# Macaron block on eight cores: another static order of the attentions, dummy matmuls in more places, the rotation table gathered once

## The chip, the cores and the metric
The program runs on the 8 cores of one Trainium2 chip, all with the same instructions. Four batches of 512 tokens are spread over them, one batch to each pair of cores, and each core holds all weights. The metric is the device time of the slowest core, in microseconds.

## The reference
On a batch of 512 tokens of 128 numbers, in this order (ln is a layer norm without gain):
```python
x = x + 0.5 * ffn(ln(x))           # causal latent attention (16 heads of 8) + 8 experts, top 2
x = x + attn(ln(x))                # full attention, 16 heads of 8
x = x + 0.5 * ffn(ln(x))           # second time, same weights
x = x + 0.5 * mosa(ln(x))          # 8 experts choose tokens, rotation, attention among them
x = x + additive(ln(x))            # 4 layers of additive attention + MLP
x = x + 0.5 * mosa(ln(x))          # second time, same weights
```
In `mosa` each expert takes its 64 best tokens; queries and keys of a chosen token are rotated with the cosines and sines of its position:
```python
sin, cos = jnp.sin(ang), jnp.cos(ang)          # 32 angles of the position
x1, x2 = x[..., :half], x[..., half:]
concatenate([x1 * cos - x2 * sin, x2 * cos + x1 * sin])
```

## The kernel before
The program is a row of parts; each part gives every engine its own in-order list. In order: `setup`, `attention` (mla1, causal), `experts` (moe1), `attention` (att, full), `attention` (mla2, causal), `experts` (moe2), `mosa` (mosa1), `additive` (four layers), `mosa` (mosa2).

**`attention`.** 16 heads are worked in 8 pairs, and the values' products in 4 groups of two pairs. Tokens are 4 tiles of 128. Each pair p passes through these steps:
- `turn_max` (TensorE, L826): queries and keys of the pair are transposed in bank 0; `turn_max_out` (ScalarE, L661 and L671) copies them out in three pieces.
- `max` (L855 on TensorE, 8 per pair; L759 or L762 on VectorE): scores of one query tile and head, of which VectorE takes the maximum of each row. In the causal case the four tiles are 512, 384, 256 and 128 keys wide. Three banks are used in turn.
- `max_rows` (GpSimd, L586 to L592): the maxima are split in three bf16 parts and put beside the queries, four steps one behind the other.
- `turn_q` (TensorE, the second turning): the queries are transposed again with these parts; `turn_q_out` (VectorE, L768) copies them out.
- `score` (TensorE, L877; 6 rounds per pair if causal, else 8), then the exponential (ScalarE, L682), and in the causal case `select` (GpSimd, L603). Three banks are used in turn, in the causal case for the second turnings too.
- `av` (TensorE, L890), one for each of the four key tiles of a group of four heads, then `av_out`, `o` and `o_out`.

No engine chooses its order at run time. A list `timed` gives every step a due time in slots; pair p's first maximum is due at slot 8p. The list is sorted once, and each engine takes its own steps in that order. The due times are constants in the code, the same for both kinds but for a few.

**Dummies.** `keep_clock` (L133) issues matmuls of a blank tile into a bank that nobody reads.

**`experts`.** After the transposes or products of the mosa values, TensorE turns h in two halves, makes the router's logits (L1218), and then for 8 experts `up` (L1226) and `down` (L1241).

**`mosa`.** VectorE finds the 64 best tokens of each expert in 8 rounds (L1499, L1501), then ranks them; TensorE turns the ranks (L1600), VectorE makes one-hots, with which TensorE gathers the tokens (L1623) and the rotation table (L1632, bank 1 into `turn`, 128 x 2 x 256). The table `rope` has the columns cos, cos, sin, sin, 32 each. Then come the projections (L1648), and VectorE's rotation (L1532 to L1536).

**`additive`.** In each layer TensorE makes `tails` (L2454), then the product with the token weights (L2466), and later the MLP (L2494, L2528). In layers 0 to 2 TensorE also folds the weights of the next layer between these; in the last there is none.


## Time and profile before
| | us |
|---|---|
| median of 3 timed runs | 464.19 |
| the three runs | 464.19, 455.56, 464.21 |
| profiled execution, device time | 455.31 |
| its span on core 3, the slowest | 453.5 |
| spans of the 8 cores | 444.9 to 453.5 |
| TensorE busy in the span | 407.2 (90%) |
| VectorE busy | 280.9 (62%) |
| ScalarE busy | 228.2 (50%) |
| GpSimd busy | 168.2 (37%) |

The times in the rows are microseconds from the start of core 3's span. On that axis mla1 lasts to about 71 us, moe1 to 108, att to 181, mla2 to 240, moe2 to 276, mosa1 to 320, the additive block to 408, mosa2 to the end. Busy time of TensorE holds the latency of a matmul behind its last column, so a busy TensorE need not be full. PEclk is the clock that TensorE was granted, as a share of 2.4 GHz.

### The profile page before, as it was taken

Reading aid. Unit: us, or ns where it says so; the run is one execution under the profiler, and the core shown is the slowest. Engines: PE = TensorE matmul, PEld = TensorE weight load, DVE = VectorE, ACT = ScalarE, POOL = GpSimd, SP = SyncE. Lnnn points to the kernel's source line nnn. Section 1 sums busy time; section 2 is a strip of 40 time slices with the busy share of each in tenths; the row PEclk is TensorE's granted clock in tenths of the full one; section 3 lists DMA queues with packets and bytes.
Section 4 is the critical chain, followed back from the end, with each engine's and each line's share of the span. In section 5 each row is a group of like instructions: output and inputs, shape, how many; then the busy total and the mean of one; then the engine's idle time right before and its main releaser. Section 6 shows DMA issues by size and latency. Waiting matters only on the chain.

```text
span 453.5 us, 8850 instructions; the slowest of 8 cores (444.9 to 453.5 us)
## 1 busy us (share of the span) xinstructions
PE 407.2 (90%) x2987; PEld 251.2 (55%) x2987; DVE 280.9 (62%) x1069; ACT 228.2 (50%) x500; POOL 168.2 (37%) x428
## 2 busy tenths in 40 slices
PE   7878888999889999878889999998899999988797
PEld 3534335677323323534435777776687878673275
DVE  5787724227888761887725237944757585828933
ACT  1588764335488865588763325334363636351131
POOL 5284563431531020384563003501545352636100
PEclk9999998899999999999998999999999999989999
DMA  5750000000000000000001770000000000000000
GB/s 113 195 161 2 1 1 1 0 2 1 2 0 1 1 2 0 1 0 4 1 1 18 231 219 3 1 3 1 1 0 2 2 1 1 1 1 0 1 1 25
DMA packets 13948, 11.38 MB, mean 25 GB/s; under 512 B 1288, under 2 KB 12880, under 8 KB 13904
## 3 DMA queue, kind: packets, MB, share of 16 engines
q1 hardware_dynamic: 13216, 10.50, 8.3%
q8 instruction: 24, 0.39, 0.4%
q10 hardware_dynamic: 688, 0.33, 0.3%
q14 instruction: 20, 0.16, 0.1%
HBM read 10.56 MB, written 0.26 MB: 24 GB/s over the span
## 4 chain that ended last, share of the span: by engine, by line
PE 59%; DVE 19%; ACT 11%; issue 4%; POOL 4%; DMA 1%; POOLq 1%; DVEq 0%; ACTq 0%
PE bank L1226 7%; PE bank L890 7%; PE bank L1241 6%; PE bank L133 4%; PE bank L877 4%; PE bank L2494 4%; DVE att_rowmax L762 3%; ACT mla_probs L682 3%; PE bank L855 3%; PE bank L2528 3%; DVE mosa_work L1501 3%; ACT attn_kT L671 3%; PE bank L826 3%; DVE mosa_best L1499 2%; DVE masked L759 2%
## 5 line engine op out<-in xcount | busy, mean ns | idle before, releaser
L759 DVE CUSTOM_DVE_ANT_0 masked<-bank,mask_wide 128x512 bf16<-128x512 f32 (+3 forms) x128 | 57.4, 488 | 18.4 <-PE bank L855 17.2
L133 PE MATMUL bank<-blank 128*128 128x512 bf16 x209 | 56.9, 383 | 4.1 <-DVE mosa_work L1501 3.3
L682 ACT ACTIVATE mla_probs<-bank 128x512 f32<-128x512 f32 (+1 forms) x96 | 47.2, 530 | 19.6 <-PE bank L877 18.7
L762 DVE TENSOR_REDUCE att_rowmax<-bank 128x1 f32<-128x512 f32 x64 | 40.5, 683 | 8.0 <-PE bank L855 8.0
L682 ACT ACTIVATE att_probs<-bank 128x512 f32<-128x512 f32 x64 | 35.2, 616 | 11.1 <-PE bank L877 10.9
L855 PE MATMUL bank<-attn_kT,mla_qT_max 128*128 128x512 bf16 (+3 forms) x128 | 35.7, 302 | 2.9 <-DVE mla_rowmax L759 1.3
L877 PE MATMUL bank<-mla_qT,attn_kT 128*128 128x512 bf16 (+3 forms) x128 | 31.6, 301 | 5.6 <-ACT mla_probs L682 5.1
L603 POOL TENSOR_SCALAR_AFFINE_SELECT mla_probs<-mla_probs 128x128 f32<-128x128 f32 (+1 forms) x96 | 30.0, 330 | 17.0 <-ACT mla_probs L682 16.0
L1241 PEld LDWEIGHTS bank<-expert_w,moe_hidden 128*128 128x128 f32 x256 | 30.8, 192 | 6.8 <-issue 6.6
L1226 PE MATMUL bank<-moe_hT,expert_w 128*128 128x512 f32 x64 | 34.5, 674 | 0.0
L1119 ACT ACTIVATE moe_hidden<-bank 128x512 f32<-128x512 f32 x32 | 17.4, 595 | 33.3 <-PE bank L1226 33.3
L1176 DVE SCALAR_TENSOR_TENSOR y<-bank,moe_gates,y 128x128 f32<-128x128 f32 x48 | 13.5, 344 | 32.6 <-PE bank L1241 32.6
L133 PEld LDWEIGHTS bank<-blank 128*128 128x128 bf16 x209 | 18.9, 102 | 22.3 <-DVE mosa_work L1501 7.3
L1241 PE MATMUL bank<-expert_w,moe_hidden 128*128 128x128 f32 x256 | 30.8, 275 | 0.0
L826 PE MATMUL bank<-identb,attn_q_parts 128*128 128x128 bf16 x192 | 18.7, 220 | 8.2 <-POOL attn_q_parts L592 6.4
L855 PE MATMUL bank<-attn_kT,att_qT_max 128*128 128x512 bf16 x64 | 23.7, 381 | 2.3 <-DVE att_rowmax L762 1.7
L671 ACT COPY attn_kT<-bank 64x512 bf16<-64x512 bf16 x42 | 24.3, 579 | 0.3
L877 PE MATMUL bank<-att_qT,attn_kT 128*128 128x512 bf16 x64 | 23.8, 383 | 0.6 <-ACT att_probs L682 0.3
L890 PE MATMUL bank<-mla_probs,attn_v_ones 128*32 128x512 f32 (+3 forms) x256 | 22.2, 442 | 0.9 <-POOL mla_probs L603 0.9
L826 PEld LDWEIGHTS bank<-identb,attn_q_parts 128*128 128x128 bf16 x192 | 13.1, 97 | 17.0 <-POOL attn_q_parts L592 12.7
L855 PEld LDWEIGHTS bank<-attn_kT,mla_qT_max 128*128 128x128 bf16 x128 | 12.2, 97 | 18.6 <-issue 8.8
L877 PEld LDWEIGHTS bank<-mla_qT,attn_kT 128*128 128x128 bf16 x128 | 11.6, 97 | 17.8 <-ACT mla_probs L682 12.7
(416 smaller groups left out, 862.4 us busy)
## 6 DMA issues: line engine op xcount, KB each, us to landing
mosa_w_qkv<-in_L_ffn_Wqkv SPq DMA_DIRECT2D x1, 1536.0 KB
expert_w<-in_L_ffn_w SPq DMA_DIRECT2D x1, 1024.0 KB, 9.3
add_wp<-in_L_attn_Wp SPq DMA_DIRECT2D x4, 256.0 KB, 5.8
add_w<-in_L_attn_W SPq DMA_DIRECT2D x4, 256.0 KB, 7.8
add_w<-in_L_attn_W SPq DMA_DIRECT2D x1, 1024.0 KB, 8.7
mosa_w_out<-in_L_ffn_Wo SPq DMA_DIRECT2D x1, 512.0 KB
add_wqk<-in_L_attn_Wq SPq DMA_DIRECT2D x1, 512.0 KB, 4.7
add_wqk<-in_L_attn_Wk SPq DMA_DIRECT2D x1, 512.0 KB, 5.8
```

The lines of the kernel that those rows point to most:

```text
L133: pe.matmul(bank[:, :], k.blank[:, 0:P], k.blank[:, :], start=True, stop=True)
L603: pool.affine_select(out=own, in_=own, compare_op=ALU.is_ge, fill=0.0, base=0, pattern=[[0, len(kts)], [1, P]], channel_multiplier=-1).the ...
L671: ins = act.copy(kT[own, p % KEY_BUFS, i - 1, :], TK[own, :])
L682: act.activation(probs[:, g % 2, 2 * (p % 2) + j, at[kt]:at[kt] + w], s2_bank("score", p, r)[:, 0:w], ACT.Exp).then_inc(probs_sb.sem, 1)
L759: dve.tensor_tensor_reduce(k.masked[:, n % 4, 0:keys(t)], S1[n % 3][:, 0:keys(t)], k.mask_wide[:, N - keys(t):N], 1.0, NEG, ALU.add, ALU.m ...
L762: dve.tensor_reduce(row, S1[n % 3][:, 0:keys(t)], AX.X, ALU.max).then_inc(max_read.sem, 1)
L826: ins = pe.transpose(dst[:, P * t:P * t + P], parts[:, t, 2 * p:2 * p + 2, :].rearrange("p h s -> p (h s)"), k.identb[:, :])
L855: ins = pe.matmul(S1[n % 3][:, 0:keys(t)], qT_max[:, p % QUERY_BUFS, P * t:P * t + P], kT[:, p % KEY_BUFS, j, 0:keys(t)], start=True, stop ...
L877: ins = pe.matmul(out[:, col:col + w], kT[:, p % KEY_BUFS, j, P * kt:P * kt + P], qT[:, buf, p % 2, q_from(kt):N], start=True, stop=True)
L890: ins = pe.matmul(AV[32 * j:32 * j + 32, q_from(kt):N], v_ones[:, kt, 4 * g + j, :], probs[:, g % 2, j, at[kt]:at[kt] + w], start=kt == ke ...
L1226: ins = pe.matmul(hid_bank(e, c)[:, :], w1[:, e, P * c:P * c + P], hT[:, :], start=True, stop=True)
L1241: ins = pe.matmul(dst, hidden[:, e % 2, c, P * t:P * t + P], w2[:, e, c, :], start=c == 0, stop=c == CH - 1)
```

## The change
The due times of the attention's steps are given anew, for the causal and the full kind apart. In the causal kind the second turning moves from 10.9 to 12.9 slots behind the pair's first maximum, the scores from 13.8 to 16.8 (pair 0: 12.8), and first turnings from at most 10.3 to at most 13.8 slots ahead. In the full kind the second turning moves from 10.9 to 11.5, scores of pair 0 from 13.8 to 13.2, first turnings from 10.3 to 9.0 ahead with copies 0.5 instead of 0.8 apart. The four value products of a group are given slots 1.0 (causal) or 0.9 (full) further apart each. Dummies are added at eight places, in `experts`, `mosa` and `additive`. In `mosa` the rotation table is gathered as one block of 64 columns (cos, sin) instead of two (cos, cos and sin, sin), 24 matmuls instead of 48, and VectorE instead of ScalarE copies it out, in eight copies that put each half where it was.
```diff
--- before.py
+++ after.py
@@ -454,27 +454,40 @@
 
 
 
-        timed, START = [], 13.8
+        if causal:
+            first_score, score, turn_ahead, out_behind, out_step, turn_q = 12.8, 16.8, 13.8, 1.0, 0.8, 12.9
+            max_behind, q_out = 0, 1.0
+            av, last_av, av_step, av_out, turn_o = 3.5, 3.0, 1.0, 3.2, 6.8
+        else:
+            first_score, score, turn_ahead, out_behind, out_step, turn_q = 13.2, 13.8, 9.0, 0.4, 0.5, 11.5
+            max_behind, q_out = 0.1, 0.4
+            av, last_av, av_step, av_out, turn_o = 2.6, 2.4, 0.9, 3.0, 6.6
+        timed = []
         for p in range(PAIRS):
             first = 8 * p
-            turning = 14.5 if p == 3 else max(first - 10.3, -2 + 4.5 * p)
+            turning = max(first - turn_ahead, -2 + 4.5 * p)
             timed.append((turning, ("turn_max", p)))
-            timed += [(turning + 1 + 0.8 * i, ("turn_max_out", p, i)) for i in range(3)]
-            timed += [(first + 2 * i + j, ("max", p, i, j)) for i in range(NT) for j in range(2)]
-            timed += [(first + 7.1, ("max_rows", p)), (first + 10.9, ("turn_q", p)), (first + (11.9 if p else 10.95), ("turn_q_out", p))]
+            timed += [(turning + out_behind + out_step * i, ("turn_max_out", p, i)) for i in range(3)]
+            timed += [(first + max_behind + 2 * t + j, ("max", p, t, j)) for t in range(NT) for j in range(2)]
+            timed.append((first + 7.1, ("max_rows", p)))
+            timed += [(first + turn_q, ("turn_q", p)), (first + turn_q + q_out, ("turn_q_out", p))] if p else [
+                (10.9, ("turn_q", 0)), (10.95, ("turn_q_out", 0))]
             if p < len(HEAD_GROUPS) - 2:
                 timed.append((first + 7.2, ("place", p + 2)))
-            timed += [(first + START + r * 8 / R, ("score", p, r)) for r in range(R)]
-            timed += [(first + START + (r + 1) * 8 / R, ("select", p, r)) for r in range(R)]
+            scores = first + (score if p else first_score)
+            timed += [(scores + r * 8 / R, ("score", p, r)) for r in range(R)]
+            timed += [(scores + (r + 1) * 8 / R, ("select", p, r)) for r in range(R)]
         for g in range(QUADS):
-            last = 8 * (2 * g + 1) + START
+            last = 8 * (2 * g + 1) + score
             ends = [last + (r + 1) * 8 / R for kt in key_order
                     for r in range(R) if (1, kt) in [c[:2] for c in rounds[r]]]
             final = g == QUADS - 1
-            behind = 2.0 if final and causal else 1.5 if final else 3.0 if causal else 2.3
-            timed += [(e + behind, ("av", g, kt)) for e, kt in zip(ends, key_order)]
-            if not final:
-                timed += [(ends[-1] + 3.7, ("av_out", g)), (ends[-1] + 6.3, ("o", g)), (ends[-1] + 7.5, ("o_out", g))]
+            if final:
+                timed += [(e + last_av, ("av", g, kt)) for e, kt in zip(ends, key_order)]
+            else:
+                timed += [(e + av + av_step * i, ("av", g, kt)) for i, (e, kt) in enumerate(zip(ends, key_order))]
+                done = ends[-1] + 3 * av_step
+                timed += [(done + av_out, ("av_out", g)), (done + turn_o, ("o", g)), (done + turn_o + 1, ("o_out", g))]
         steps = [s for _, s in sorted(timed, key=lambda e: e[0])]
         steps = [("x_turned",), ("qkv",)] + steps + [("end",)]
         in_x = ("x_turned", "turn_max") if causal else ("x_turned", "turn_max", "turn_q")
@@ -1205,13 +1218,16 @@
                               stop=True).then_inc(k.router_ps, 1)
                 if name == "moe1":
                     turn_values(pe, k, VALUES)
+                    keep_clock(pe, k, bank[5], 5)
                 else:
                     join_values(pe, k, VALUES)
+                    keep_clock(pe, k, bank[5], 3)
                 for i in range(HALVES):
                     pe.wait_ge(s_h, i + 1)
                     for t in range(HT):
                         ins = pe.transpose(T[i][:, P * t:P * t + P], h[:, HT * i + t, :], k.ident[:, :])
                     ins.then_inc(s_hps, 1)
+                    keep_clock(pe, k, bank[5], 1)
                 for t in range(NT):
                     if t % HT == 0:
                         pe.wait_ge(s_hsb, t // HT + 1)
@@ -1433,8 +1449,6 @@
                 act.wait_ge(s_xps, 1)
                 act.copy(xg[:, :], XG[:, :]).then_inc(s_xsb, 1)
                 gates(2)
-                act.wait_ge(s_tps, 1)
-                act.copy(turn[:, :, :], both(TURN[:, :])).then_inc(s_tsb, 1)
                 act.wait_ge(s_qkps, 1)
                 act.copy(rest[:, :, :], both(RESTS[:, :])).then_inc(s_restsb, 1)
                 act.wait_ge(s_vps, 1)
@@ -1527,7 +1541,14 @@
 
                 for i in range(3):
                     scatters(i)
-                dve.wait_ge(s_tsb, 1)
+                dve.wait_ge(s_tps, 1)
+                for g in range(2):
+                    first, second = (slice(ROT * g + ROT // 2 * i, ROT * g + ROT // 2 * (i + 1)) for i in range(2))
+                    dve.tensor_copy(turn[first, 0, :], TURN[first, 0:GROUP])
+                    dve.tensor_copy(turn[second, 0, :], TURN[first, 0:GROUP])
+                    dve.tensor_copy(turn[first, 1, :], TURN[second, 0:GROUP])
+                    dve.tensor_copy(turn[second, 1, :], TURN[second, 0:GROUP]).then_inc(s_tsb, 1)
+                dve.wait_ge(s_tsb, 2)
                 dve.wait_ge(s_qkps, 1)
                 dve.tensor_tensor(rot_a[:, :, :], both(TURNS[:, :]), turn[:, 0:1, :].to_broadcast([P, 2, GROUP]), ALU.mult)
                 own(dve.tensor_tensor(rot_b[:, :, :], both(SWAPPED[:, :]), turn[:, 1:2, :].to_broadcast([P, 2, GROUP]),
@@ -1594,7 +1615,7 @@
                     keep_clock(pe, k, bank[2], 7)
                 for r in range(ROUNDS - 2 if make_rot else 0, ROUNDS):
                     pe.wait_ge(steps, round_done[r])
-                    keep_clock(pe, k, bank[2], 4)
+                    keep_clock(pe, k, bank[2], 4 if r < ROUNDS - 1 else 9)
                 pe.wait_ge(s_rkm, 1)
                 for c in range(NT):
                     ins = pe.transpose(RANKT[:, R // 2 * c:R // 2 * (c + 1)].bitcast(BF16), rank[:, P * c:P * c + P],
@@ -1625,14 +1646,13 @@
                 ins.then_inc(s_xps, 1)
                 spread(2)
                 pe.wait_ge(k.rope_made, 4)
-                for s in range(2):
-                    for c in range(NT):
-                        for part in range(3):
-                            for g in range(2):
-                                ins = pe.matmul(TURN[ROT * g:ROT * g + ROT, GROUP * s:GROUP * s + GROUP],
-                                                k.rope_parts[:, part, c, ROT * s:ROT * s + ROT],
-                                                onehot[:, c, GROUP * g:GROUP * g + GROUP],
-                                                start=c + part == 0, stop=c + part == NT + 1)
+                for c in range(NT):
+                    for part in range(3):
+                        for g in range(2):
+                            ins = pe.matmul(TURN[ROT * g:ROT * g + ROT, 0:GROUP],
+                                            k.rope_parts[:, part, c, ROT // 2:ROT // 2 + ROT],
+                                            onehot[:, c, GROUP * g:GROUP * g + GROUP],
+                                            start=c + part == 0, stop=c + part == NT + 1)
                 ins.then_inc(s_tps, 1)
 
                 pe.wait_ge(k.rot_made, 4)
@@ -1653,7 +1673,7 @@
                     ins = pe.matmul(V[half, D * (e // 2):D * (e // 2) + D], xg[:, MK * e:MK * e + MK],
                                     w_qkv[:, e, 2 * D:3 * D], start=True, stop=True)
                 ins.then_inc(s_vps, 1)
-                pe.wait_ge(s_tsb, 1)
+                pe.wait_ge(s_tsb, 2)
                 spread(3)
                 if make_rot:
                     fold_rows(pe, k, SCORES[0], 1)
@@ -2455,12 +2475,12 @@
                                   start=True, stop=True).then_inc(tail_ps.sem, 1)
 
                     if i == 0:
-                        keep_clock(pe, k, bank[5], 3)
+                        keep_clock(pe, k, bank[5], 6)
                     turn_shifted(0)
                     keep_clock(pe, k, bank[5], 1)
                     tails(0)
                     tails(1)
-                    keep_clock(pe, k, bank[5], 2 if i == 0 else 1)
+                    keep_clock(pe, k, bank[5], 3)
                     pe.wait_ge(w_ok.sem, w_ok(i, 1))
                     for t in range(NT):
                         ins = pe.matmul(U, src[:, t, :], weight[:, t:t + 1], start=t == 0, stop=t == NT - 1)
@@ -2508,10 +2528,12 @@
                         pe.wait_ge(ss_ok.sem, ss_ok(i, 3))
                         fold_joined_head(pe, k, JOIN, ahead)
                     else:
-                        keep_clock(pe, k, bank[4], 9)
+                        keep_clock(pe, k, bank[4], 13)
                     turn_normed(0)
                     if ahead < DEPTH:
                         fold_joined_tail(pe, k, JOIN, ahead)
+                    else:
+                        keep_clock(pe, k, bank[4], 3)
                     if i == 0:
                         pe.wait_ge(w.mlp_in, MLP_IN)
                     up(0, range(0, CH // 2))
```

## Rows read from the trace of the kernel before
**Rows 1.** Cores: span and mean granted TensorE clock
```profile
core 2: 444.9 us, clock 1.000
...
core 3: 453.5 us, clock 0.985
...
core 7: 449.3 us, clock 0.996
```
**Rows 2.** Chain that ended last, in order of time: start us, us, what
```profile
76.48 6.42 PE bank L1226 x8
...
84.68 1.72 PE bank L1226 x4
...
245.89 5.23 PE bank L1226 x8
...
379.46 2.65 PE bank L2494 x12
...
400.70 3.79 PE bank L2494 x12
```
**Rows 3.** Windows, core 3: stretch, its us, busy us of PE, PEld, DVE, ACT, POOL, PEclk, DMA
```profile
76.00:78.00 2.00, 2.00 (x5) 1.15 (x5) 1.09 (x11) 0.43 (x2) 0.00 (x0) 0.50 0.00 0
```
**Rows 4.** Windows, as above: a stretch of mla1 and one of att
```profile
30.00:45.00 15.00, 11.81 (x109) 6.12 (x107) 11.31 (x49) 12.60 (x26) 8.07 (x32) 1.00 0.01 2
...
145.00:170.00 25.00, 24.16 (x151) 7.72 (x149) 18.49 (x34) 19.69 (x39) 5.11 (x20) 1.00 0.01 2
```
**Rows 5.** Waits of TensorE in mla1 (two) and att: total us, times, longest
```profile
PE bank L826 <- POOL attn_q_parts L592: 3.2, 5, 1.0
...
PE bank L877 <- ACT mla_probs L682: 2.5, 5, 0.8
...
PE bank L826 <- ACT attn_kT L671: 1.3, 1, 1.3
```
**Rows 6.** Timeline of mla1 (POOL, PE), and two groups of the page's part 5
```profile
31.34 0.21 POOL L586 CAST attn_q_parts<-mla_rowmax 128x8 bf16<-128x8 f32 x1
...
32.50 0.40 PE L826 MATMUL bank<-identb,attn_q_parts 128*128 128x128 bf16 x4 [1.04 <-POOL attn_q_parts L592]
...
L759 DVE CUSTOM_DVE_ANT_0 masked<-bank,mask_wide 128x512 bf16<-128x512 f32 (+3 forms) x128 | 57.4, 488 | 18.4 <-PE bank L855 17.2
...
L682 ACT ACTIVATE mla_probs<-bank 128x512 f32<-128x512 f32 (+1 forms) x96 | 47.2, 530 | 19.6 <-PE bank L877 18.7
```
**Rows 7.** Timeline, TensorE where dummies stand or are added: start, us, what, idle before
```profile
73.78 0.44 PE L1213 MATMUL bank<-ident,moe_h 128*128 128x128 f32 x2 [1.03 <-DVE moe_h L1138]
...
243.60 0.44 PE L1213 MATMUL bank<-ident,moe_h 128*128 128x128 f32 x2 [0.49 <-DVE moe_h L1138]
...
292.87 1.89 PE L133 MATMUL bank<-blank 128*128 128x512 bf16 x8
...
295.12 0.26 PE L1600 MATMUL bank<-identb,mosa_rank 32*128 32x32 bf16 x4 [0.37 <-DVE mosa_rank L1513]
...
347.58 0.38 PE L133 MATMUL bank<-blank 128*128 128x512 bf16 x1
...
347.90 1.05 PE L2466 MATMUL bank<-add_weight,y 128*128 128x1 f32 x8
...
397.77 0.44 PE L2427 MATMUL bank<-ident,add_zn 128*128 128x128 f32 x2 [0.99 <-DVE add_zn L2394]
...
427.29 0.26 PE L1600 MATMUL bank<-identb,mosa_rank 32*128 32x32 bf16 x4 [1.10 <-DVE mosa_rank L1513]
```
**Rows 8.** Chain that ended last, mosa1: gather of the table, projections
```profile
299.90 2.74 PE bank L1632 x48
...
302.64 2.80 PE bank L1648 x96
```
**Rows 9.** Groups by form, VectorE's 64x256 copy; timeline of mosa1, start of the rotation
```profile
L1552 DVE COPY mosa_probsT<-bank 64x256 f32<-64x256 f32 x2 | 0.9, 427 | 1.6 <-PE bank L1688 1.6
...
305.56 0.69 DVE L1532 TENSOR_TENSOR mosa_rot_a<-bank,mosa_turn 128x512 f32<-128x512 f32 x1 [4.25 <-PE bank L1648]
```

## Prediction
> **What bounds the kernel now.** I read the cores first: the slowest, core 3, spans 453.5 us at a mean granted clock of 0.985, core 2 spans 444.9 us at 1.000, and core 7 spans 449.3 us at 0.996 [rows 1]. The kernel ends when its slowest core ends, and cores that lost clock end late. All my sums are made against the profiled execution: span 453.5 us, device time 455.31 us, so 1.8 us lie around the span. One of the three timed runs (455.56) agrees with it; the other two (464.19, 464.21) are 1.9% above, and the median is one of those. A run like these two would come out 8.6 us above my number.
>
> Next the chain of waits. TensorE holds most of it, so I looked for places where the same work takes longer there. Eight first-layer expert matmul pieces take 6.42 us in moe1 and 5.23 us in moe2, where four take 1.72 us later on; twelve pieces of the additive block take 3.79 us in its last layer and 2.65 us in the one before [rows 2]. The window on the first of them says why: TensorE is busy all of its 2 us, but at a granted 0.50, the 1.2 GHz level [rows 3]; the other two carry the same mark, the stretched durations. Ahead of each of these places it had stood idle in small pieces: 1.03, 0.49 and 0.99 us [rows 7].
>
> Then the attentions. In the causal one TensorE is busy 11.81 of 15 us, ScalarE 12.60, VectorE 11.31: nobody is full, so a dependence in the order written out by hand sets the pace. In the full one TensorE is busy 24.16 of 25 us: it is the bound itself [rows 4]. The waits name the dependence: in one causal attention the second turning stands 3.2 us in five pieces for GpSimd's row-maximum parts, and scores stand 2.5 us for ScalarE's exponentials [rows 5]. The longest stall of TensorE for GpSimd is 1.04 us, before the turning at 32.50 us, 1.16 us after the first of GpSimd's four steps began [rows 6]. While it stands there, everything queued behind it (maxima for VectorE, scores for ScalarE) stands too.
>
> **The order in the causal attentions (two of them).** The second turning of pair p moves from 10.9 to 12.9 slots after the pair's first maximum, its scores from 13.8 to 16.8 (pair 0: 12.8). Written out as lists, the old TensorE order has three maxima of the next pair between the last maximum of p and the turning, the new one has five. GpSimd needs about 1.2 us for its four steps. The two added maxima are VectorE's at 0.49 us each on the mean [rows 6], so the turning has about 1 us more of cover, as long as the worst stall. The first turnings go earlier (13.8 slots ahead instead of 10.3), and the values' products, two of which stood back to back, are spread with scores and maxima between. GpSimd's row maxima of pair p stood behind all six selects of pair p - 2; now they stand behind four of them, but these belong to scores that are three slots later. TensorE issues those four scores well ahead of the turning, so this wait should be covered. No instruction is added or lost. What can be won: at most all of 3.2 + 2.5 = 5.7 us; ScalarE's load alone would let each 15 us shrink by 2.4 [rows 4], which leaves room for that. What can be lost: scores start later and one or two more exponentials remain when the maxima are over, at 0.53 us each [rows 6], and nothing else then covers them: 1.0 us. I take the GpSimd stalls whole and a third of ScalarE's: 3.2 + 0.8 = 4.0 us for each causal attention, **-8.0 us** (range -11.4 to +2.0).
>
> **The order in the full attention.** TensorE is full; only holes count. The one large hole is 1.3 us, where a turning waits for ScalarE's key copies of pair 3 [rows 5]. The new order packs these copies 0.5 slots apart instead of 0.8 and puts the turning 0.6 slots later. Three quarters of it should go: **-1.0 us** (range -2.0 to +0.7, the loss again being products behind the last scores).
> The densest stretch, 24.16 of 25 us, is granted 1.00, the 2.4 GHz level [rows 4]; so a denser TensorE costs nothing in my sum. The Trainium skill (TensorE: Matmul & The Clock Gate, Part 1) states that a peak-current limiter holds a whole die at 13/16 of the clock once three of its cores run dense matmuls. No stretch here shows that. By the page the change could bring it on; an estimate from it would make those 24.16 us into 29.7.
>
> **Dummies in clock gaps.** A dummy costs 0.215 us of TensorE (eight take 1.89 us including the drain of the last [rows 7]). Where they fill a hole they cost nothing until the hole is full.
> - moe1: five dummies, 1.08 us, before the h transposes, in a hole of 1.03 us: 0.05. moe2: three, 0.65 us, in a hole of 0.49 us: 0.1. The single ones fall before waits. Together 0.1 to 0.3; I take 0.15.
> - Additive, layers 1 to 3: the dummies ahead of the product with the weights go from 1 to 3. The weights are ready when the single dummy ends: the product starts at 347.90, right behind the dummy of 347.58 [rows 7], and the chain passes through both. So 2 x 0.215 = 0.43 us in each of three layers: **+1.3 us**. In layer 0 they fall beside VectorE's work: 0.
> - Additive, last layer: four more before a turn that had waited 0.99 us [rows 7], three more behind it, before ScalarE's hT copy: 0.
> - mosa, last round of maxima, 4 to 9: five more are 1.08 us. In mosa2 TensorE waited 1.10 us there: 0. In mosa1 it came late, with eight dummies in a row, and waited 0.37 us only [rows 7]; what is over, about 0.55 us, pushes the rank transposes, on which VectorE's one-hots hang: **+0.55 us**.
> Sum +2.0 us (0.15 + 1.3 + 0.55).
>
> What they buy: on core 3's chain 6.42 - 3.44 = 2.98, 5.23 - 3.44 = 1.79 and 3.79 - 2.65 = 1.14 us, 5.9 in all [rows 2]. Another core then ends last: core 7's 449.3 us hold (1 - 0.996) x 449.3 = 1.8 us of lost clock [rows 1], so 447.5 without; 453.5 - 447.5 = 6.0 us bounds the gain. The clock falls on some cores and not on others in the same program, so one fall may stay on one of eight cores: I take 1.0 us off. **-5.0 us** (range -6.0 to 0).
>
> **Rotation gathered once (two mosa blocks).** The gather was 48 matmuls and 2.74 us on the chain, directly followed by the 96 pieces of the projections, 2.80 us [rows 8]. Half go: -1.37 us. The copy of 0.59 us leaves ScalarE, and VectorE gets eight copies of 32 x 256 from PSUM, behind which its rotation products and, through them, the scores are queued. The nearest row is a 64 x 256 copy at 0.427 us; back to back the start of the next hides some of it, so between 0.35 and 0.43 us each, 2.8 to 3.4 us in all. VectorE is free: its third scatter ends at 301.31 us and it then idles 4.25 us [rows 9]. The gather would end at 301.3, the copies at 304.2 to 304.8, the projections at 304.2 instead of 305.5. So VectorE is just in time or up to 0.5 us late. Had it not been idle, the copies would cost their 3 us. I take -1.25 us per block, **-2.5 us** (range -2.7 to -1.5).
>
> **Sum.** 453.5 - 8.0 - 1.0 + 2.0 - 5.0 - 2.5 = 439.0 us of span, + 1.8 = 440.8: I say **441 us**.
>
> **The rivals.**
> - The fillers do not hold the clock, or the clock falls elsewhere as the work shifts: they cost 2.0 and the 5.0 stays. 441 + 5 = 446 us. For it: core 2 kept its clock with the same holes [rows 1], so the holes alone do not decide. Against: all holes of the three places get filled. 0.13.
> - The new order only moves the stall: maxima no longer wait, but ScalarE, with more exponentials left at the end, sets the end of each causal attention. 441 + 8 = 449 us. For it: the tail after the last maximum is a chain of ScalarE, GpSimd and products. Against: 2.5 + 3.2 us of stalls are named in the trace. 0.18.
> - A whole die runs at a lower clock as TensorE gets denser, and the time comes out where the two long runs were: 441 + 8.6 = 450 us. The page of the Trainium skill named above would have it so; for it from the runs is only that two of three were long. 0.07.
> - Slower: GpSimd's row maxima now stand behind four selects of scores that themselves are later. If ScalarE lags by a whole exponential round, maxima, turning and scores wait in a ring in each of the 14 later causal pairs. To pass 464 us, the 23 us from 441 need 1.6 us a pair, more than the worst stall now (1.04). From there it decides; 464 us or more. 0.05.
> - As forecast, 437 to 446 us: 0.50. Better, since every stall of both kinds goes (down to 434): 0.07.
>
> A change of under 2% can't be told from none here: against 455.3 that is 446.2 to 464.4. Faster takes the forecast, the better case and half of the first rival: 0.63. Slower: 0.06. The rest, 0.31, lies within. The range 434 to 451 leaves out the slower case and the far ends, and takes in the long runs of the forecast.
>
> **What would show it.** Granted clock 1.00 in moe1's and moe2's first expert and in the last additive layer, and expert pieces x8 at 3.4 us. In the causal attentions no wait of TensorE for GpSimd's parts over 0.3 us, and the window from first maximum to last product shorter by 4 us. In mosa the gather at 1.4 us for 24 and VectorE's rotation starting under 0.5 us after the projections. In the additive layers three dummies ahead of the product and 0.4 us more each. Wrong it is if ScalarE waits as long as before in the causal attentions, if the clock falls on any core by more than 0.005, or if the second turning still waits for GpSimd.

## Result and profile after

The kernel after took 436.35 us (median of 6 runs), before 464.14 us in the same job; the ratio is 0.958, 95% interval 0.955 to 0.960. A part of the runs, of either kernel, had cores held at a lower granted clock for long stretches (told at the end), and the ratio leaves them out: it compares 436.1 to 436.4 us with 455.5 and 455.6. The profiled execution took 436.29 us with a span of 434.5, 19.0 less than the 453.5 that my sum started from; I had forecast 14.5 less.

The cores, as in [rows 1]:

```profile
core 2: 434.1 us, clock 0.999
core 3: 434.5 us, clock 1.000
...
core 7: 430.7 us, clock 1.000
```

No core is below 0.999 in this execution; in two of the three others that the ratio uses, one core stood at 0.995. The slowest is one of four whose mla1 takes some 3 us longer (63.0 to 63.7 for 60.1 to 60.9); which cores these are, and how many, changes from run to run. Core 3's chain of waits, to be held against [rows 2] and [rows 8] (start, us, what):

```profile
76.58 1.72 PE bank L1242 x4
...
235.97 1.72 PE bank L1242 x4
...
283.61 1.43 PE bank L1652 x24
285.16 3.02 PE bank L1668 x96
...
362.52 2.65 PE bank L2514 x12
...
383.82 2.65 PE bank L2514 x12
```

The twelve pieces of the last layer take what they take one layer earlier (before: 3.79). The gather of the rotation is 24 pieces and 1.43 us for 48 and 2.74. Windows of core 3, columns as in [rows 3]: mla1, att, moe1's first expert, and the additive block's last layer:

```profile
30.00:45.00 15.00, 14.30 (x136) 7.51 (x139) 13.00 (x58) 14.13 (x30) 9.15 (x35) 1.00 0.01 2
140.00:165.00 25.00, 24.08 (x159) 7.75 (x158) 14.71 (x28) 19.77 (x39) 4.25 (x16) 1.00 0.00 1
71.00:73.00 2.00, 2.00 (x6) 0.90 (x5) 1.61 (x17) 1.13 (x2) 0.00 (x0) 1.00 0.00 0
...
385.00:387.00 2.00, 2.00 (x14) 1.79 (x14) 0.00 (x0) 1.97 (x5) 0.50 (x1) 1.00 0.00 0
```

In the same 15 us of mla1 TensorE does 136 pieces where it did 109, and it and ScalarE are now busy 14.3 and 14.1 of 15 us [rows 4]: in this stretch both are close to full. Its waits, for [rows 5]:

```profile
PE bank L868 <- DVE mla_rowmax L772: 0.9, 4, 0.3
PE bank L890 <- ACT mla_probs L695: 0.8, 2, 0.6
...
PE bank L839 <- POOL attn_q_parts L605: 0.5, 1, 0.5
```

GpSimd's 3.2 us fell to 0.5, in one piece, and ScalarE's 2.5 to 0.8. The clearest view of the whole is one that I had not used for the forecast: the time from each stage's first transposes to those of the next, on TensorE's timeline of core 3 (us; mosa2 to the end of the span). The forecast is that of my sum, sorted by stage.

| stage | before | after | change | forecast |
|---|---|---|---|---|
| start | 5.05 | 4.82 | -0.2 | 0 |
| mla1 | 68.73 | 63.66 | -5.1 | -4.0 |
| moe1 | 34.47 | 31.67 | -2.8 | -2.9 |
| att | 72.94 | 70.63 | -2.3 | -1.0 |
| mla2 | 62.41 | 57.10 | -5.3 | -4.0 |
| moe2 | 32.87 | 31.65 | -1.2 | -1.7 |
| mosa1 | 44.07 | 43.75 | -0.3 | -0.7 |
| additive | 88.28 | 87.52 | -0.8 | +0.2 |
| mosa2 | 44.68 | 43.70 | -1.0 | -1.25 |
| taken off for one fall that stays | | | | +0.9 |
| sum | | | -19.0 | -14.5 |

These durations repeat within 0.1 us between cores and chips as long as the granted clock is the same, mla1 apart (60.1 to 63.7 us in this one execution), so one profile of a kernel prices an edit in the other stages to about a tenth of a us. The experiments are read that way.

### The profile page after: what moved, and what is told of

Same layout as the page of the kernel before. It is cut to its first block, busy times and chain, and to the rows that moved or that the text cites. A ratio compares the mean times of both kernels' runs of the same rounds, so it can differ in the third digit from the quotient of the medians.

```text
span 434.5 us, 8846 instructions; the slowest of 8 cores (430.7 to 434.5 us)
## 1 busy us (share of the span) xinstructions
PE 404.1 (93%) x2978; PEld 249.7 (57%) x2978; DVE 286.9 (66%) x1085; ACT 225.4 (52%) x498; POOL 167.9 (39%) x428
## 4 chain that ended last, share of the span: by engine, by line
PE 66%; DVE 15%; ACT 9%; POOL 5%; issue 3%; DMA 1%; DVEq 0%; ACTq 0%; POOLq 0%
PE bank L903 8%; PE bank L133 7%; PE bank L1257 6%; PE bank L1242 5%; PE bank L890 4%; PE bank L868 4%; PE bank L2514 3%; PE bank L2550 3%; DVE att_rowmax L775 3%; ACT mla_probs L695 2%; PE bank L839 2%; PE bank L2474 2%; PE bank L829 2%; PE bank L1733 2%; DVE masked L772 2%
## 5 line engine op out<-in xcount | busy, mean ns | idle before, releaser
L133 PE MATMUL bank<-blank 128*128 128x512 bf16 x248 | 66.5, 383 | 4.1 <-DVE mosa_work L1515 3.3
L133 PEld LDWEIGHTS bank<-blank 128*128 128x128 bf16 x248 | 22.7, 101 | 25.8 <-DVE mosa_work L1515 7.3
L868 PE MATMUL bank<-attn_kT,mla_qT_max 128*128 128x512 bf16 (+3 forms) x128 | 33.5, 302 | 3.3 <-DVE mla_rowmax L772 1.7
L1242 PE MATMUL bank<-moe_hT,expert_w 128*128 128x512 f32 x64 | 29.9, 595 | 0.0
L903 PE MATMUL bank<-mla_probs,attn_v_ones 128*32 128x512 f32 (+3 forms) x256 | 23.1, 444 | 0.6 <-DVE mla_o L790 0.5
```

Of the source, the lines that this page charges most:

```text
L133: pe.matmul(bank[:, :], k.blank[:, 0:P], k.blank[:, :], start=True, stop=True)
L868: ins = pe.matmul(S1[n % 3][:, 0:keys(t)], qT_max[:, p % QUERY_BUFS, P * t:P * t + P], kT[:, p % KEY_BUFS, j, 0:keys(t)], start=True, stop ...
L903: ins = pe.matmul(AV[32 * j:32 * j + 32, q_from(kt):N], v_ones[:, kt, 4 * g + j, :], probs[:, g % 2, j, at[kt]:at[kt] + w], start=kt == ke ...
L1242: ins = pe.matmul(hid_bank(e, c)[:, :], w1[:, e, P * c:P * c + P], hT[:, :], start=True, stop=True)
```

## The experiments

### One part at a time, on the kernel before (e1 to e4)

```diff
# e1: the new slots in the causal attentions only     e2: in the full attention only
-        timed, START = [], 13.8
+        if causal:            # e2: if not causal
+            ... the change's slots
+        else:
+            ... the slots of before
# e3: all new dummies, nothing else     e4: the rotation's gather and copies, nothing else
```

> The kernel before with the new due times in the two causal attentions alone. Theory that the parts add up: the stage times of the whole change show 5.3 and 5.1 us less in mla1 and mla2, so about 10.4 us less in all, 445 us against 455.5, with the clock falls of before still there in some form. Rival, that part of those 10 us comes from the clock or from the other edits: under 8 us less, over 447.5 us. In the trace the wait of TensorE for GpSimd's parts in mla1 should fall from 3.2 us to 0.5 us as it did in the whole change.

> The kernel before with the new due times in the full attention alone. Theory that the parts add up: 2.3 us less, as in the stage times of the whole change, 453.2 us. My term of the prediction said 1.0 us less, 454.5 us. Rival: the full attention gains only beside the other edits, no change.

> The kernel before with the eight places of dummies alone. Theory that they hold the clock: granted clock 0.999 or more on all cores, 5 to 6 us won on the slowest core, 0.7 us lost in additive layers 1 to 3 and 0.55 us in mosa1: 4.3 to 5 us less, about 450.5 us. Rival, that the clock was held by the shifted phase of the work and not by the dummies: at least one core stays under 0.995 and the time is 454 us or more.

> The kernel before with the rotation table gathered once alone. From the chains of the two mosa blocks (0.96 us less each between the token gather and the scores): 1.9 us less, 453.6 us. My term said 2.5 us less, 453.0 us. Rival: the time it saves is given back by the wait for VectorE's eight copies, no change.

On this chip cores 0 to 3 stood at a clock of 0.81 for stretches of 15 us, three or more on every one, in each of these kernels. So I take the slowest of cores 4 to 7 (median of the runs), where the clock was the higher, and the stages of core 5.

| kernel | slowest of cores 4 to 7 | what its stages show |
|---|---|---|
| before | 452.7 | |
| e1, causal order | 441.2 | mla2 62.4 to 57.0; att 72.95 as before |
| e2, full order | 449.8 | att 72.9 to 70.7; mla2 62.5 as before |
| e3, dummies | 450.5 | moe1 31.66 on each of cores 4 to 7; mosa1 44.7 (+0.6); additive 87.85 |
| e4, rotation | 452.1 | mosa1 43.1 (-1.0); falls to 0.50 at 72 to 77 us and in the last layer stay |

The order is worth 11.5 + 2.9 us by the slowest core; by the stages of the first table it is 5.1 + 5.3 + 2.3 = 12.7 of 19.0 us, two thirds of the gain. Each attention's gain is there whole without the rest of the change: my rival that the stall would only move falls. The dummies held the clock in moe1 and in the last layer on all four of these cores; their costs are in the same trace. e3 came out 2.2 us below before, where I expected 4.3 to 5. Two pieces of the difference are on record: its moe2 took 32.5 to 32.8 us for 31.66, at a clock of 0.81 that the dummies do not stop, and the slowest core of before had a clock of 0.987 here (median) for 0.985 on the first chip.

On cores 0 to 3 the dummies brought nothing. The additive block of e3 took 92.8 to 93.3 us there, with a clock of 0.81 in two or three of its four layers and of 0.50 from 397 to 400 us, in its last layer, in spite of the dummies. By the slowest of all eight cores e3's runs took 458.6 to 466.0 us and those of before 457.2 to 468.1, so that on this chip the dummies alone did not shorten the program. My expectation of 0.999 on all cores failed. The rival's two signs came (a core below 0.995, 454 us or more), mostly by the clock of 0.81, which neither of them had foreseen. e4's gain hides in the noise of the falls that it leaves in place, and only the stage prices it.

### Which part of the causal order (e5 to e7), on the kernel after

```diff
# e5: scores and second turnings early again
-            first_score, score, ..., turn_q = 12.8, 16.8, ..., 12.9
+            first_score, score, ..., turn_q = 13.8, 13.8, ..., 10.9
# e6: first turnings late again
-            ... turn_ahead ... = ... 13.8 ...
+            ... turn_ahead ... = ... 10.3 ...
# e7: values' products bunched again
-            av, last_av, av_step, av_out, turn_o = 3.5, 3.0, 1.0, 3.2, 6.8
+            av, last_av, av_step, av_out, turn_o = 3.0, 2.0, 0.0, 3.7, 6.3
```

> The kernel after with one thing put back in the causal order: scores of every pair at 13.8 slots and the second query's turning at 10.9, as before; first turnings and values' products stay new. Each causal attention stage (from its first transposes of x to those of the next stage) took 68.4 and 62.4 us before and takes 60.2 and 57.0 after, the first with about 3 us of its difference in the start-up. Theory A, the later scores: an early score waits for GpSimd's selects, which stand behind its row maxima, and holds all of TensorE's order back; then this kernel gives back at least two thirds of the gain, the second causal stage is 60.6 us or more, and the whole is 443 us or more. Theory B, the spread of the values' products: this kernel keeps most of the gain, the second stage stays below 58.8 us and the whole below 440 us. Control for both: the kernel after, in the same call, 436.3 us.

> The kernel after with the causal order's first turnings at 10.3 slots ahead of their maxima, as before, in place of 13.8. The turnings are late only if the copies on ScalarE and VectorE behind them don't end in time; before, TensorE's waits for those copies were smaller than those for GpSimd. Theory A (the later scores carry the gain): 1 us or less per causal stage given back, the second causal stage at 57.0 to 58.0 us, the whole 436.5 to 438.5 us. Rival: the turnings ahead are what fills the gaps; then 2 us or more per stage, second stage 59 us or more, the whole 440 us or more.

> The kernel after with the causal order's products with the values put back where they were (3.0 slots behind the scores, all tiles' products in one slot, outputs at 3.7 and 6.3). Theory A: the values' products wait for the exponentials of ScalarE, which is busy 14.1 of 15 us in the densest window, so bunching them costs something, but the smaller part: 0.5 to 1.5 us per causal stage, second stage 57.5 to 58.5 us, the whole 437.5 to 439.5 us. Theory B, the spread carries the gain: second stage 60 us or more, the whole 442 us or more.

> The kernel after itself, on the chip of the other three, as their yardstick: 436.3 us with every part's granted clock at 0.999 or above on the undisturbed die, second causal stage 57.0 us, first expert block 31.7 us, second expert block 31.7 us. In the kernel with the old order and the new fillers the second expert block took 32.6 us with a short fall of the clock. If that fall is the chip's, it is here too (32.6 us); if it hangs on what the order of attention does ahead of the block, it isn't (31.7 us).

Measured, with the ratio to before and its interval: the kernel after 0.962 (0.960 to 0.965), e5 0.971 (0.969 to 0.973), e6 0.970 (0.967 to 0.972), e7 0.968 (0.965 to 0.971). mla2 begins with the L819 transposes and ends with the L1228 ones. TensorE's timeline of core 7, first the kernel after, then e5:

```profile
167.28 0.38 PE L819 MATMUL bank<-ident,x 128*128 128x128 f32 x2
...
224.28 0.33 PE L1228 MATMUL bank<-ident,moe_h 128*128 128x128 f32 x1
```

```profile
169.20 0.27 PE L819 MATMUL bank<-ident,x 128*128 128x128 f32 x1
...
228.27 0.33 PE L1228 MATMUL bank<-ident,moe_h 128*128 128x128 f32 x1
```

224.28 - 167.28 = 57.00 us, and 228.27 - 169.20 = 59.07. The same subtraction gives 58.68 for e6 and 58.78 for e7. So the three parts give 2.07, 1.68 and 1.78 us, 5.5 in all, against the 5.4 that mla2 gained. (They are put back nearly as they were: pair 3's first turning stands at 13.7 slots in e6, before at 14.5.) **Both my theory and its rival are wrong**: no part carries the gain; three nearly equal ones, each taken out by itself, sum to the whole. e6 is the clear miss: I expected 1 us or less, since I had seen no great wait for the copies behind the first turnings. Its waits in mla2 show what the early turnings prevent:

```profile
PE bank L839 <- ACT mla_probs L695: 1.6, 3, 1.2
PE bank L868 <- DVE mla_rowmax L772: 0.7, 3, 0.3
PE bank L890 <- ACT mla_probs L695: 0.6, 1, 0.6
```

A late turning now waits behind ScalarE's exponentials, 1.2 us at once. In e7 two other waits grow, TensorE's maxima for VectorE and its values' products for GpSimd's selects:

```profile
PE bank L868 <- DVE mla_rowmax L772: 1.6, 6, 0.5
PE bank L903 <- POOL mla_probs L616: 0.7, 2, 0.5
```

The windows of mla2 on core 7, columns as in [rows 3], of before, the kernel after and e5, show the rest:

```profile
178.17:240.59 62.42, 52.72 (x438) 27.97 (x436) 41.77 (x186) 41.74 (x89) 36.42 (x116) 1.00 0.01 2
```

```profile
167.28:224.28 57.00, 52.55 (x441) 28.19 (x439) 41.23 (x186) 41.23 (x89) 36.31 (x116) 1.00 0.01 2
```

```profile
169.20:228.27 59.07, 53.60 (x441) 27.50 (x440) 41.15 (x186) 41.75 (x89) 36.49 (x116) 1.00 0.01 2
```

Before, TensorE was idle for 9.7 us of mla2, in the kernel after for 4.5: the 5.4 us are nearly all idle time. In the variants it is idle for 5.5, 5.8 and 5.7 us, so 1.0 to 1.4 us of each loss are waits. The rest is in its busy time (52.55 us in the kernel after, 53.60, 52.87 and 53.06 in the variants) although the instructions are the same. A matmul's record holds its latency (0.38 us for a dummy, though dummies in a row start 0.215 us apart), so short pauses can hide in it; that the rest is such pauses is my reading and not shown. GpSimd's stalls, which I had credited with 3.2 us, stay small in e5:

```profile
PE bank L839 <- POOL attn_q_parts L605: 0.7, 1, 0.7
```

There the second turnings and scores stand at their old slots, so those stalls were not a matter of those slots alone.

The control answers its own question: its moe2 took 34.3 us on each of cores 4 to 7 (31.65 in the table above), with a clock of 0.81 that e1 to e4 show there for a shorter time. e5 to e7 took 34.3 there too, whatever their order. So that fall goes with the chip and not with the order of attention.

### The added dummies, and a trimmed version (e8, e9)

```diff
# e8: kernel after without the added dummies: none in moe1 and moe2, 4 in mosa's last round,
#     3 and 2 in layer 0, 1 in later layers, 9 and none in the last layer
# e9: kernel after with
-                    keep_clock(pe, k, bank[2], 4 if r < ROUNDS - 1 else 9)
+                    keep_clock(pe, k, bank[2], 9 if r == ROUNDS - 1 and not make_rot else 4)
-                    keep_clock(pe, k, bank[5], 3)
+                    keep_clock(pe, k, bank[5], 3 if i == 0 else 1)
#     and four of the eight rotation copies (partitions 0 to 63) as act.copy on ScalarE
```

> The kernel after without the dummy matmuls that the change adds: none ahead of and behind the transposes of both expert blocks, 4 in the last round of each mosa block, 3 and 2 in the additive block's first layer, 1 in its later layers, 9 and none in its last. Theory C, the added dummies prevent falls of the granted clock to 0.50: such falls come back, on most cores at the first expert block's transposes (2.8 us for the stage, 31.7 to 34.5 us) and in the additive block's last layer (about 1 to 1.5 us), less 0.6 us in the first mosa block and 0.2 us in each of three later layers that are saved; the slowest core 2 to 4 us above the kernel after in the same call. Rival D: with the new order of attention the gaps ahead of the expert blocks are short, so that the clock holds without dummies; then the whole is 0.5 to 1.5 us below the kernel after. Second question: in the kernel after on the last chip the granted clock stood at 0.81 for 15 us in the second expert block, a stretch with TensorE busy without a gap (stage 34.3 us in place of 31.7). Theory E, the dummies ahead of it bring that about: it is gone here. Rival F, it comes with the block's own matmuls: it is here as well, where the kernel after has it.

> The kernel after with three small changes of mine: 1 dummy for 3 behind the tails in the additive block's layers 1 to 3, 4 for 9 in the last round of the first mosa block, and the first four of the eight 32x256 rotation copies on ScalarE, whose partitions are 0 to 63, beside the other four on VectorE. Terms: layers 1 to 3 save 0.22 us each (0.7), the first mosa block 0.63 us, and the copies, now 3.5 us in a row with rotation products 0.4 us behind the projections, at most 0.4 us per mosa block. Expected 1.3 to 2.1 us below the kernel after in the same call. Rivals: the clock falls in a layer or in the mosa block for want of a dummy (1 to 2 us given back, no gain); ScalarE and VectorE reading one bank of PSUM at once slow each other, then the copies end no earlier and the gain is 1.3 us.

> The kernel after, as the yardstick of the two others on their chip: 436 to 441 us. First expert block 31.7 us if the granted clock holds, second expert block 31.7 us at 1.00 or 34.3 us if the clock stands at 0.81 for 15 us as on the last chip.

In every run of e8 and of its control some cores were held at 0.81 for long; I compare the slowest of the others. Kernel after: 434.0 to 434.7 us over its runs. e8: 434.1 to 434.8 in three runs (432.4 in one that left only two such cores). e9: 432.5 to 432.9, and 434.3 to 434.6 us of device time in three of its four runs. In e8 falls to 0.50 are back. TensorE's timeline and windows of its core 1:

```profile
67.59 0.44 PE L1226 MATMUL bank<-ident,moe_h 128*128 128x128 f32 x2 [1.03 <-DVE moe_h L1151]
68.26 0.44 PE L1226 MATMUL bank<-ident,moe_h 128*128 128x128 f32 x2 [0.23 <-DVE moe_h L1151]
```

```profile
70.00:72.00 2.00, 2.00 (x4) 0.72 (x4) 1.64 (x16) 1.03 (x2) 0.00 (x0) 0.56 0.00 0
72.00:74.00 2.00, 2.00 (x4) 0.82 (x3) 0.95 (x6) 1.42 (x3) 0.00 (x0) 0.59 0.00 0
```

The same idle 1.03 us as in [rows 7], then a granted clock near the 1.2 GHz level. Cores 0 and 6 have the same 1.03 us and keep their clock, so the hole alone does not decide. moe1 takes 32.87 us on cores 1 and 7, 1.2 more than with dummies; moe2 does on cores 0, 1 and 7; core 6 has no fall in either. Core 0 has one more in mosa2, at 407 to 411 us, which costs it 1.7 us. The additive block kept its clock without the added dummies on these four cores and took 86.4 us, where the kernel after takes 87.5. So the verdict on the dummies is divided, and the 2 to 4 us that I expected e8 to lose did not come: **the ones in the expert blocks are worth 1.2 to 2.4 us on the cores that would fall, the ones in the first mosa block (0.63) and in layers 1 to 3 of the additive block (1.15 in all) cost 1.8 us**, and the slowest core comes out where it was. Theory C holds for the expert blocks, on some cores and at less than half the price that I gave it in moe1 (1.2 for 2.8 us), and finds no support in the last layer (in e4, with the old order, that layer's fall came on four of eight cores and costs 1.5 us: 87.9 for 86.4). e9 keeps the first kind and drops the second: mosa1 43.12 us, additive 86.36, clock 0.999 or 1.000 on all cores of the profiled run, 1.5 to 1.8 us gained, within the 1.3 to 2.1 expected.

Sharing the rotation copies between two engines gave nothing. They run side by side on one bank, at other partitions, at 0.36 us (ScalarE) and 0.42 us (VectorE) each; VectorE's took 0.41 to 0.43 us without ScalarE beside it, so it is not slowed, and its products start right behind the projections instead of 0.4 us later. Yet mosa1's 43.12 us is e8's 43.11, which has all eight on VectorE. Those 0.4 us were hidden.

### The full attention's spread (e10), on e9

```diff
-            av, last_av, av_step, av_out, turn_o = 2.6, 2.4, 0.9, 3.0, 6.6
+            av, last_av, av_step, av_out, turn_o = 2.3, 1.5, 0.0, 3.7, 6.3
```

> My trimmed version of the kernel after (1 dummy for 3 in the additive block's layers 1 to 3, 4 for 9 in the first mosa block's last round, half of the rotation copies on ScalarE), with one thing put back in the full order of attention: the values' products as before (2.3 slots behind the scores and 1.5 in the last quad, all tiles' products in one slot). The stage of full attention took 72.93 us before and takes 70.64 in the kernel after and in the trimmed version, where I had forecast 1.0 us of gain. Theory G: the turnings and their copies, which lie closer behind one another, carry it; TensorE's one wait for ScalarE's copy of the turned keys fell from 1.3 to 0.3 us, and the values' spread even brought two waits for VectorE's copy of the output, 1.2 us in all. Then the stage stays at 71.4 us or less here. Rival H: the spread carries it, as one of three equal parts in the causal order; then the stage is 72.2 us or more. Between the two each carries a share. The other stages as in the trimmed version: second causal stage 57.0, first mosa block 43.1, additive block 86.4 us; the whole 434.5 us plus what the stage loses.

Ratio to before 0.958 (0.954 to 0.961). TensorE's timeline of core 5 where att begins and ends:

```profile
97.45 0.38 PE L819 MATMUL bank<-ident,x 128*128 128x128 f32 x2
...
169.29 0.27 PE L819 MATMUL bank<-ident,x 128*128 128x128 f32 x1
```

71.84 us against 70.64: the spread gives 1.2 of the 2.3 us, the rest of the order, with its closer copies, the other 1.1. Each carries half, as the expectation's middle case has it. The windows of the stage, columns as in [rows 3], of before (core 3), of after (core 3) and of e10 (core 5), say where the time stands:

```profile
108.25:181.20 72.95, 67.06 (x423) 26.39 (x422) 51.84 (x113) 51.86 (x104) 17.98 (x63) 1.00 0.00 1
```

```profile
100.15:170.78 70.63, 65.68 (x423) 26.68 (x421) 52.01 (x113) 51.73 (x104) 17.99 (x63) 1.00 0.00 1
```

```profile
97.45:169.29 71.84, 66.87 (x422) 26.13 (x422) 51.75 (x113) 51.46 (x104) 17.97 (x63) 1.00 0.00 1
```

TensorE is idle for 5.9, 4.95 and 4.97 us of these. So of the 2.3 us of the full order only 0.9 are idle time; 1.4 came off its recorded busy time, with as many matmuls, and the 1.2 us of the spread are of this kind whole. The one listed wait that grows in e10 is that of the maxima for VectorE (1.9 us in eight pieces, for 1.3 in six), while after's 1.2 us for VectorE's copy of the output goes.

## Why the prediction came out as it did

The direction held, and each part gained or cost in the stage where I had put it. The time lay 4.7 us below the forecast, inside the range, mostly because both orders gave more than I had priced. By the steps of the prediction:

- **Causal order, -4.0 each**: measured -5.1 and -5.3 (5.4 on other cores). The term was mis-sized, and its reasoning failed in one step: I priced the order by two named stalls, credited the moved turnings and scores with all of it, and gave the spread and the early first turnings nothing of their own. The runs show three parts of 1.7 to 2.1 us each. The bound that I had worked out (all of 3.2 + 2.5 = 5.7 us) was nearly reached.
- **Full order, -1.0**: measured -2.3. The hole of 1.3 us [rows 5] did shrink, to 0.3, as forecast. The step that failed is "TensorE is full; only holes count": 1.4 of the 2.3 us came off time in which TensorE's row says busy, and the spread, which I gave nothing, is worth 1.2. Busy time with a matmul's latency in it is no proof that the engine can't be fed faster.
- **moe dummies 0.15, additive layers +1.3, mosa1 +0.55**: the chain holds +0.63 for mosa1 (e8 to after) and 1.15 for the three layers (e9 to after): well sized. The expert blocks' dummies cost nothing that can be seen: moe1 takes 31.66 us with them, and as much without them on the cores of before that kept their clock. That the last layer's dummies cost nothing fits e8 and e9, whose additive blocks both take 86.4 us.
- **Clock, -5.0**: by the stages of core 3 the falls cost 2.8 (moe1), 1.2 (moe2) and 1.5 us (last layer), 5.5 in all; no core of the profiled execution kept one where it costs time, so what I had taken off for that was not needed. moe2's fall was priced at 1.79 from the one long piece and cost 1.2. That the dummies alone bring this is shown only in part. In before the falls differ from core to core: moe1's came on five of eight, at 1.2 us on three and 2.8 on two, the last layer's on seven. With the new orders and the new rotation and no added dummy (e8), of the four cores that were not held down two had moe1's, at 1.2 us, and none the last layer's. Four cores are too few to tell a share of the orders from chance; it stays open.
- **Rotation, -1.25 per mosa block**: -0.96 (e4, e8) and -1.0. The gather gave 1.3 us (2.74 to 1.43), and 0.2 came back in the projections (3.02 us for 2.80). VectorE was indeed 0.4 us late: copies at 285.08 and 0.43 us apart, rotation products at 288.59, which costs nothing (e9). A further 0.4 us came off the additive block's first layer with the rotation change (86.8 to 86.4); I have no cause for it.
- **The rival of a lower clock** was real: the profiled run of the kernel after does not show it, but two of its six runs took 451.0 and 458.1 us (last section), where I had 450. It was not a matter of a whole die, and before has it too.
- **The signs**: the gather's time, the start of the rotation, the additive layers and the clock in the three places came as written. Two did not: one wait for GpSimd's parts of 0.5 us is left, where I had said none over 0.3, and the second turning does still wait, once. By my own list of what would be wrong this last one counts against me, although 2.7 of the 3.2 us are gone.

VectorE's copies and rotation, kernel after:

```profile
285.08 0.41 DVE L1547 COPY mosa_turn<-bank 32x256 f32<-32x256 f32 x1
...
288.13 0.43 DVE L1550 COPY mosa_turn<-bank 32x256 f32<-32x256 f32 x1
288.59 0.69 DVE L1553 TENSOR_TENSOR mosa_rot_a<-bank,mosa_turn 128x512 f32<-128x512 f32 x1
```

## What to carry to other kernels

Where a hand-written order sets the pace, don't price it by one named stall. In the causal stages the gain came near to all named stalls together (5.4 of 5.7 us), and no single group of slots carried it; in the full one it was more than the one hole that I had counted (2.3 for 1.3 us), since part of it hid in TensorE's busy time. Measure from one stage's first instruction to the next one's: in most stages that repeats to a tenth of a us where whole runs differ by several, and prices each edit alone. Dummies paid only ahead of a stretch that would run at the lower clock; put each in a hole that is there, and take out again those that stand on the chain.

## What was unexpected of the hardware

The granted clock falls in two ways, which the mean of a core mixes. One is to 0.50, behind small idle pieces, for 3.4 or 6.8 us in before. The other is to 0.81 in the midst of solid work. Windows of the kernel after on another chip (core 7 of the control beside e5), in moe2:

```profile
232.00:238.00 6.00, 6.00 (x34) 4.09 (x33) 2.25 (x8) 1.45 (x3) 0.00 (x0) 1.00 1.04 293
239.00:253.00 14.00, 14.00 (x66) 9.85 (x66) 4.12 (x15) 3.25 (x6) 0.00 (x0) 0.81 0.40 89
254.00:260.00 6.00, 5.72 (x45) 4.77 (x44) 3.98 (x19) 3.22 (x6) 0.49 (x2) 1.00 0.49 169
```

TensorE is busy throughout; the stage takes 34.3 us for 31.7. On that chip and on e10's such stretches of 4 to 15 us came in the expert blocks on each of the eight cores. Added dummies are not needed for them: e1 has none and shows 0.81 at 240 to 246 us, and moe2 took 32.5 to 32.8 us on cores 4 to 7 in e3, with them, as in e1, e2 and e4, without. On e8's chip neither it nor the control had one in moe2 on a core that kept its clock elsewhere. Whether dummies bring them on in the additive block stays open: on cores 0 to 3 of one chip e3 had them in several layers, e2 on two of the cores, e1 and e4 on none. In the long form two cores together are held down. The control beside e8, its cores, and windows of core 4:

```profile
core 1: 430.4 us, clock 1.000
core 2: 453.0 us, clock 0.929
core 3: 451.8 us, clock 0.930
core 4: 449.0 us, clock 0.933
core 5: 448.8 us, clock 0.933
core 6: 433.6 us, clock 1.000
```

```profile
12.00:14.00 2.00, 2.00 (x16) 1.03 (x13) 0.98 (x6) 0.71 (x3) 1.26 (x4) 0.90 0.93 261
14.00:90.00 76.00, 73.15 (x489) 40.85 (x489) 42.82 (x197) 45.97 (x95) 44.14 (x131) 0.81 0.16 45
90.00:170.00 80.00, 77.36 (x423) 37.35 (x426) 55.79 (x126) 48.92 (x94) 15.49 (x55) 0.81 0.00 1
170.00:174.00 4.00, 3.91 (x26) 0.82 (x18) 0.82 (x2) 3.00 (x6) 2.51 (x8) 0.89 0.00 0
174.00:300.00 126.00, 119.81 (x870) 71.65 (x871) 78.80 (x308) 70.04 (x151) 46.49 (x133) 1.00 0.19 43
```

160 us at 0.81 cost this core 15 to 19 us. The Trainium skill (TensorE: Matmul & The Clock Gate, Part 1) names a peak-current limiter with a clock of 13/16, 0.8125, and the level agrees with these rows. It states that the limiter takes a whole die; here cores 2 and 3 had 0.93 while 0 and 1 of their die had 1.00, and the measurement decides. The kernel before has such executions as well (cores at 0.87 and 0.93 on the same chip), so the change did not bring them about; whether it makes them more frequent, these few runs can't tell.
